# Four edits to the weight stage of a conditional residual kernel: a split in quarters, two low parts and a turn moved, one load behind stores

## The chip, the core and the metric

The kernel runs on one core of a Trainium2 chip. TensorE (PE) multiplies and transposes, with PEld as its weight loads, VectorE (DVE), ScalarE (ACT) and GpSimd (POOL) work element by element, and SyncE (SP) issues nearly all DMAs. Each engine has its own instruction stream, written out by hand here, and streams meet only in semaphore waits. The metric is the device time of one execution in microseconds (us).

## What is computed

```python
x: (128, 64, 1024) f32, weight: (1024, 1024), codebook: 128 values, rank-64 lora_A, lora_B
lora_delta = lora_B @ lora_A * (32.0 / 64)
cb = codebook / clip(max(abs(codebook)), 1e-8)
scale = exp(scale_log)                      # one per row and group of 128 columns
normalized = (weight + lora_delta) / scale
quantized = cb[searchsorted((cb[:-1] + cb[1:]) * 0.5, normalized)]
w = (quantized - normalized) + normalized
w_eff = w * scale + lora_delta
out = x + x @ w_eff.T
```

## The kernel before

The 1024 rows of the weight are eight **weight tiles** of 128 rows, t = 0 to 7. The 8192 rows of x are 32 **groups** of 256. All products are made of high and low parts: an array is rounded to a high part, the low part is the difference, and three products (high by high, low by high, high by low) are summed.

**What one weight tile passes through.** PE makes `lora_delta` for it (`make_delta`, L960), VectorE adds that to the loaded weight and divides by the scale (`add_delta` L525, `normalize` L531). Then the codebook value is chosen: ScalarE makes a mask for each of eight codebook steps (L809), and VectorE copies the step's value where the mask holds (`pick`, L576). A ninth, the rest, runs in a loop of one turn (`masks_rest` L819 and `pick_rest` L587; the value of L587 lies in SBUF as the mask does, that of L576 in PSUM). For the tiles 0 and 1 the first four steps are summed on PE instead (L1005). GpSimd then finishes the tile in five operations, each waiting for the one before (`finish`: L412, L414, L416, L421, L424); they begin when VectorE signals `picked`, and end with the tile's `w_eff`. The last tile, 7, is finished by VectorE itself (L633 to L644). PE turns `w_eff` into PSUM (`turn_w`, L977, eight transposes), ScalarE writes the high part (`hi_of_w`, L779), VectorE the low part (`lo_of_w`, L555), and only then may PE turn the next tile, as there is one buffer.

**The four resident groups of x.** VectorE transposes groups 0 to 3 (`prepare_x`, L471), ScalarE makes their high parts (L769), and GpSimd their low parts (`split_resident`, L402): groups 0 and 1 ahead of `finish(0)`, 2 behind `finish(1)`, 3 behind `finish(2)`.

**The units.** While weight tiles are still being made, PE multiplies the eight resident row tiles of x by the weight columns that are ready: b = 0 to 3 is a pair of weight tiles, and unit u = 8b + t is 24 products of 256 columns into one of three banks (L992). The units of b wait for `lo_of_w` of both tiles of the pair, so unit 8 waits for tile 3, unit 16 for tile 5, unit 24 for tile 7. Two tables, `turns_at` and `deltas_at`, set behind which unit PE turns a tile or makes a `lora_delta`; turns 2 to 7 stand behind units 3, 7, 11, 14, 19 and 21. ScalarE copies a finished unit out (`put_unit`, L785) into one of four slots; it needs the slot's earlier store to have landed, and PE needs the copy of unit u - 3 before unit u. SyncE stores unit after unit (`store_units`, L304), with loads of further x groups between (`next_x`, L289). `next_x(RES)` to `next_x(RES + STD + 1)` load groups 4 to 7; group 4 overwrites inputs of the `lora_delta` products, so its load waits for the last of those (`delta_made`).

**After the units.** Groups 4 and 5 follow as four tiles of 512 columns, while VectorE and ScalarE prepare weight sums; then a loop over the other 26 groups uses seven products per group in place of eight (`multiply`, L1048 to L1050). From unit 22 on PE has work without a gap to the end.

**VectorE's order around the change**, for each tile t of 2 to 7: picks 1 and 2, a transpose of x if t is 2 or 3, picks 3 and 4, `next_tile` (L525, L531 for tile t + 1), for t = 4 and 6 `lo_of_w(t - 2)`, pick 5, for t = 2 `lo_of_w(0)`, picks 6 and 7, for t = 2 `lo_of_w(1)`, pick 8, for t = 4 and 6 `lo_of_w(t - 1)`, and the rest. Behind the last tile: L633, L635, L637, `lo_of_w(6)`, L642, L644, the transpose of group 4, `lo_of_w(7)`.

**ScalarE's order at the end of the stage:** put of unit 19, `hi_of_w(6)`, puts of 20 and 21, `hi_of_w(7)`, puts of 22 and 23.

Of the kernel before, what the change touches and what calls it, by code (L numbers as in the profile page):

```python
# [17 lines left out]
ALU = mybir.AluOpType  # L18
ACT = mybir.ActivationFunctionType
AX = mybir.AxisListType  # L20
F32 = mybir.dt.float32
# [13 lines left out]
def cond_residual_kernel(nc, x, codebook, weight, scale_log, lora_a, lora_b, out):  # L35
# [7 lines left out]
    C = I // P  # L43
# [27 lines left out]
    with ExitStack() as ctx:  # L71
# [6 lines left out]
        def sem(name):  # L78
            return ctx.enter_context(nc.semaphore(name))
# [6 lines left out]
        def at(name, shape, kb, dt=F32):  # L86
            return nc.alloc_sbuf_tensor_at(name, shape, dt, offset=base + kb * KB)
# [3 lines left out]
        x_hi = [at(f"x_hi{r}", [P, C, GR], 64 + 16 * r, F32R) for r in range(RES)]  # L91
        x_lo = [at(f"x_lo{r}", [P, C, GR], 72 + 16 * r, F32R) for r in range(RES)]
# [110 lines left out]
        xlo_ready = sem("xlo_ready")  # L203
# [14 lines left out]
        UNITS = NB * RT  # L218
# [7 lines left out]
        def y_unit(u):  # L226
            return y_out[:, 0, u % 4 * OB:(u % 4 + 1) * OB]

        def w_cols(w, t):
            return w[:, :, t // 4, :, t % 4 * P:(t % 4 + 1) * P]  # L230

        def turned_w():
            return p_turn[:].rearrange("p (a c) n -> p a c n", a=2)
# [15 lines left out]
        def turned_x(g):  # L249
            return x_t1[:] if g == 1 else x_t[:]  # L250
# [28 lines left out]
        @block.sync  # L279
        def _(sp):  # L280
            def load_early(g):
                dst = x_raw[:, 1] if g % 2 else x_even[:]
                for a in range(Q):
                    sp.dma_start(dst[32 * a:32 * a + 32], xg[g, a]).then_inc(x_in[g % 2], 16)

            def load_x(g, slot):
                for a in range(Q):
                    src = xg[g, a] if isinstance(g, int) else xg[bass.ds(g, 1), a].rearrange("g j b k -> (g j) b k")
                    sp.dma_start(x_raw[32 * a:32 * a + 32, slot], src).then_inc(x_in[slot], 16)  # L289

            def load_w(t):
                if t >= 3:
                    sp.wait_ge(q_back, t - 2)
                sp.dma_start(w_raw[:, t % 3], wt[t]).then_inc(w_in[t % 3], 16)

            def next_x(g):
                sp.wait_ge(xt_ready, g - 1)
                load_x(g, g % 2)

            def store_units(first, last):  # L300
                for u in range(first, last):
                    sp.wait_ge(y_ready, u + 1)
                    t, b = u % RT, u // RT
                    sp.dma_start(og[t][:, b * OB:(b + 1) * OB], y_unit(u)).then_inc(unit_gone[u % 4], 16)  # L304

            sp.dma_start(b_sb, lb).then_inc(b_in, 16)
            sp.dma_start(a_sb[:], lora_a).then_inc(a_in, 16)
            load_w(0)
            load_early(0)
            load_w(1)  # L310
            load_early(1)
            load_w(2)
            sp.wait_ge(xt_ready, 1)
            load_early(2)
            load_w(3)
            sp.wait_ge(xt_ready, 2)
            load_early(3)
            load_w(4)
            load_w(5)
            store_units(0, 5)  # L320
            load_w(6)
            store_units(5, 9)
            load_w(7)
            store_units(9, 16)
            sp.wait_ge(delta_made, OT)
            next_x(RES)
            next_x(RES + 1)
            store_units(16, UNITS - 4)
            next_x(RES + STD)
            store_units(UNITS - 4, UNITS)  # L330
            next_x(RES + STD + 1)

            for t in range(2 * STD):
                sp.wait_ge(y_ready, UNITS + t + 1)
                sp.dma_start(og[RT + t], y_out[:, t % 2]).then_inc(y_gone[t % 2], 16)

            def turn(n, last):
                for i in range(2):
                    if not last:
                        sp.wait_ge(turned, n * 4 + 2 * i + 2)  # L340
                        load_x(n * 2 + (RES + STD + i + 2), i)
                    for h, wants in ((1, 4), (0, 6)):
                        row = n * 4 + (2 * (RES + STD + i) + h)
                        dst = og[row] if isinstance(n, int) else og[bass.ds(row, 1)].rearrange("t p o -> (t p) o")
                        if h == 0:
                            sp.wait_ge(c11_copied, n * 2 + (i + 1))
                            sp.nop(nofuse=True)
                        sp.wait_ge(merged, n * 12 + (6 * i + wants))
                        sp.dma_start(dst, y_out[:, h]).then_inc(y_gone[h], 16)

            turns = SG // 2
            with sp.Fori(0, turns - 1) as n:
                turn(n, False)
            turn(turns - 1, True)
            for i in range(2):
                sp.wait_ge(y_gone[i], 16 * (STD + SG))

        @block.gpsimd
        def _(pool):
# [39 lines left out]

            def split_resident(g):  # L400
                pool.wait_ge(xhi_ready, g + 1)
                pool.tensor_tensor(x_lo[g][:], turned_x(g), x_hi[g][:].bitcast(F32),  # L402
                                   ALU.subtract).then_inc(xlo_ready, 1)

            def finish(t):

# [46 lines left out]
        def _(dve):  # L453
# [8 lines left out]
            def prepare_x(g):  # L462

                dve.wait_ge(x_in[g % 2], 64 * (g // 2 + 1))
                if g >= 2:
                    dve.wait_ge(xhi_ready, g if g > 2 else 1)
                    dve.wait_ge(xlo_ready, g if g > 2 else 1)
                raw = x_even[:] if g < RES and g % 2 == 0 else x_raw[:, g % 2]
                src = raw.rearrange("p b (c i) -> p b c i", i=32)
                dst = turned_x(g).rearrange("p c (b j) -> p b c j", j=32)  # L470
                dve.transpose(dst, src).then_inc(xt_ready, 1)  # L471
# [81 lines left out]
            def lo_of_w(t):  # L553
                dve.wait_ge(whi_ready, t + 1)
                dve.tensor_tensor(w_cols(w_lo, t), turned_w(), w_cols(w_hi, t).bitcast(F32),  # L555
                                  ALU.subtract).then_inc(wlo_ready, 1)
# [10 lines left out]
            def pick(t, first, last):  # L567
                q = q_of(t)[:]
                for k in range(first, last + 1):
                    j = k - summed_pieces(t)  # L570
                    if j == 1:
                        dve.wait_ge(wq_set, t + 1)
                    else:
                        dve.wait_ge(piece_done, copied(t) + j - 1)
                    dve.wait_ge(mask_made, copied(t) + j)
                    dve.copy_predicated(q, mask[:, (t + k - 1) % 4].bitcast(U16),  # L576
                                        lists[:, NCB + k:NCB + k + 1].broadcast_to([P, I])).then_inc(piece_done, 1)
# [12 lines left out]
            def rest_of(t):  # L590
                pick_rest(t)
                dve.wait_ge(rest_done, rest(more, t + 1, 0))
                dve.nop(nofuse=True).then_inc(picked, 1)  # L593

            def next_tile(t):
                add_delta(t + 1)
                normalize(t + 1)
# [11 lines left out]
            for t in range(SUMMED_TILES, OT):  # L609
                pick(t, 1, 2)  # L610
                if t < RES:
                    prepare_x(t)
                pick(t, 3, 4)
                if t < OT - 1:
                    next_tile(t)
                if t in (4, 6):
                    lo_of_w(t - 2)
                pick(t, 5, 5)
                if t == 2:
                    lo_of_w(0)  # L620
                pick(t, 6, 7)
                if t == 2:
                    lo_of_w(1)
                pick(t, FIXED, FIXED)
                if t in (4, 6):
                    lo_of_w(t - 1)
                rest_of(t)

            dg, one = diagonal(OT - 1)
# [133 lines left out]
        def _(act):  # L763
# [58 lines left out]
            def put_units(first, last):  # L822
                for u in range(first, last):
                    put_unit(u)
# [14 lines left out]
            for k in range(SUMMED):  # L839
                for part in range(3):  # L840
                    ins = act.activation(step_w[:, part, k], ident[:], ACT.Copy, scale=rise_parts[:, part, k:k + 1])
# [33 lines left out]
                    put_unit(puts_at[t][FIXED + 1])  # L875
            put_unit(19)
            hi_of_w(OT - 2)
            put_units(20, 22)
            hi_of_w(OT - 1)
            put_units(22, 24)  # L880

            def hi_of_t(i, made):
                act.wait_ge(t_made[i], made)
# [62 lines left out]
        def _(pe):  # L946
# [3 lines left out]
            for t in range(OT):  # L950
                ins = pe.transpose(pb[:, t * P:(t + 1) * P], b_sb[:, t], ident[:])
# [62 lines left out]
            turn_w(0)  # L1014
            turn_w(1)
            pe.wait_ge(wq_set, SUMMED_TILES)
            turns_at = {3: 2, 7: 3, 11: 4, 14: 5, 19: 6, 21: 7}
            deltas_at = {0: 4, 5: 5, 8: 6, 12: 7}
            for b in range(NB):
                pe.wait_ge(wlo_ready, 2 * b + 2)  # L1020
# [109 lines left out]
```

## Time and profile before

| | |
|---|---|
| median of three runs | 734.74 us (734.31 to 735.18) |
| the profiled execution | 735.82 us |
| its span, first to last instruction | 734.0 us |
| PE busy | 684.8 us, 93% |
| DVE busy | 458.4 us, 62% |
| ACT busy | 260.0 us, 35% |
| POOL busy | 226.8 us, 31% |
| mean granted TensorE clock | 0.969 |

Times inside the trace count from the span's start. The execution lasts 1.82 us longer than the span. A timeline row gives start, duration, engine, line, operation, output from inputs, count and, in brackets, the idle time of the engine ahead of it with the instruction whose end ended it. The granted clock is a share of 2.4 GHz: 1.00 is 2.4 GHz and 0.50 is 1.2 GHz. Shares of the whole span say little here, as the first 160 us and the rest have different limits.

### The profile page before, as it was taken

The page shows a single profiled execution, that of the slowest core. Times are in us where ns is not written, and L with a number is a line of the kernel's source. Part 1 is how long each engine was busy: PE and PEld are TensorE (multiplying, and loading weights), DVE is VectorE, ACT ScalarE, POOL GpSimd, SP SyncE. Part 2 cuts the span into 40 slices and gives each one's busy share as a digit, 9 for nine tenths or more (in the row PEclk, how much of TensorE's full clock was granted, in tenths as well). Part 3 has the DMA queues.
Part 4 walks back from the last instruction along what each step waited for, and adds up shares of the span by engine and source line. Part 5 has one row for each costly group of instructions (what it writes and reads, how often), then busy time and mean ns, then how long its engine had stood idle before and what let it go on. Part 6 is the DMA issues. An engine that isn't in the chain of part 4 may idle for free.

```text
span 734.0 us, 9728 instructions
## 1 busy us (share of the span) xinstructions
PE 684.8 (93%) x3298; PEld 566.1 (77%) x3298; DVE 458.4 (62%) x497; ACT 260.0 (35%) x340; POOL 226.8 (31%) x172
## 2 busy tenths in 40 slices
PE   3923979989999999999999999999999999999997
PEld 1312968989988888888888888888888888888886
DVE  5999998987943555555555555555555555555542
ACT  2866888833332222222222222222222222222210
POOL 3296866520021222222222222222222222222210
PEclk9965989999999999999999999999999999999999
DMA  9431111161611334433334444434334344333311
GB/s 193 99 83 33 58 59 57 45 143 45 144 58 58 106 100 110 115 103 100 111 114 114 114 114 114 114 114 114 114 114 114 114 113 114 102 112 92 95 58 57
DMA packets 50068, 72.19 MB, mean 98 GB/s; under 512 B 4672, under 2 KB 41664, under 8 KB 50048
## 3 DMA queue, kind: packets, MB, share of 16 engines
q1 hardware_dynamic: 48864, 71.84, 35.2%
q10 hardware_dynamic: 1184, 0.10, 0.1%
q8 instruction: 11, 0.18, 0.1%
q14 instruction: 9, 0.07, 0.0%
HBM read 38.37 MB, written 33.55 MB: 98 GB/s over the span
## 4 chain that ended last, share of the span: by engine, by line
PE 82%; DVE 10%; issue 3%; ACT 2%; DMA 1%; POOL 1%; DVEq 0%; ACTq 0%
PE acc L992 13%; PE p_delta L1048 10%; PE p_delta L1050 10%; PE p_delta L1049 10%; PE acc L1048 6%; PE p_turn L1048 6%; PE acc L1050 6%; PE p_turn L1050 6%; PE p_turn L1049 6%; PE acc L1049 6%; DVE w_q L576 5%; DVE w_q L587 1%; ACT mask L809 1%; PE p_delta L960 1%; DMA s_log<-in_L_cond_scale_log_dram 1%
## 5 line engine op out<-in xcount | busy, mean ns | idle before, releaser
L440 POOL TENSOR_TENSOR op_f_s<-op_f_a,op_f_b 128x512 f32<-128x512 f32 x26 | 33.6, 1291 | 409.6 <-DVE op_f_b L692 409.6
L894 ACT CAST op_hi_a<-op_f_a 128x1024 fp32r<-128x1024 f32 x26 | 27.4, 1052 | 273.0 <-DVE op_f_a L692 273.0
L992 PE MATMUL acc<-w_hi,x_hi 128*128 128x256 f32 (+1 forms) x320 | 95.7, 315 | 8.1 <-DVE w_lo L555 5.7
L992 PE MATMUL acc<-w_lo,x_hi 128*128 128x256 f32 (+1 forms) x320 | 94.3, 311 | 0.0
L992 PE MATMUL acc<-w_hi,x_lo 128*128 128x256 f32 (+1 forms) x320 | 94.2, 311 | 0.0
L1048 PE MATMUL p_delta<-w_hi,op_hi_a 128*128 128x512 f32 x208 | 80.9, 389 | 0.0
L1049 PE MATMUL p_delta<-w_lo,op_hi_a 128*128 128x512 f32 x208 | 80.9, 389 | 0.0
L1050 PE MATMUL p_delta<-w_hi,op_lo_a 128*128 128x512 f32 x208 | 80.9, 389 | 0.0
L576 DVE COPY_PREDICATED w_q<-mask,acc 128x1024 f32<-128x1024 uint16 x56 | 74.4, 1328 | 2.7 <-DVE w_q L587 1.4
L992 PEld LDWEIGHTS acc<-w_hi,x_hi 128*128 128x128 f32 x320 | 63.4, 198 | 14.4 <-DVE w_lo L555 6.2
L697 DVE TENSOR_TENSOR op_lo_a<-op_f_a,op_hi_a 128x1024 fp32r<-128x1024 f32 x26 | 31.9, 1226 | 65.9 <-POOL op_f_s L446 65.9
L894 ACT CAST op_hi_s<-op_f_s 128x512 fp32r<-128x512 f32 x78 | 48.5, 622 | 52.8 <-POOL op_f_s L440 25.0
L992 PEld LDWEIGHTS acc<-w_lo,x_hi 128*128 128x128 f32 x320 | 63.5, 198 | 2.5
L992 PEld LDWEIGHTS acc<-w_hi,x_lo 128*128 128x128 f32 x320 | 63.4, 198 | 2.5
L701 DVE TENSOR_TENSOR y_out<-y_out,acc 128x512 f32<-128x512 f32 x52 | 35.8, 688 | 44.6 <-PE acc L1050 44.6
L809 ACT ACTIVATE mask<-w_raw,pieces 128x1024 bf16<-128x1024 f32 x56 | 61.6, 1149 | 1.6 <-DVEq L593 1.0
L701 DVE TENSOR_TENSOR u<-u,p_delta 128x512 f32<-128x512 f32 x26 | 17.9, 688 | 67.2 <-PE p_delta L1050 67.2
L697 DVE TENSOR_TENSOR op_lo_s<-op_f_s,op_hi_s 128x512 fp32r<-128x512 f32 x78 | 53.3, 685 | 0.0
L701 DVE TENSOR_TENSOR y_out<-u,p_turn 128x512 f32<-128x512 f32 x52 | 35.6, 684 | 19.5 <-PE p_turn L1050 19.5
L1050 PEld LDWEIGHTS p_delta<-w_hi,op_lo_a 128*128 128x128 f32 x208 | 39.0, 188 | 8.1
L1049 PEld LDWEIGHTS p_delta<-w_lo,op_hi_a 128*128 128x128 f32 x208 | 39.0, 188 | 8.1
L1048 PEld LDWEIGHTS p_delta<-w_hi,op_hi_a 128*128 128x128 f32 x208 | 39.0, 188 | 8.1
(139 smaller groups left out, 1528.5 us busy)
## 6 DMA issues: line engine op xcount, KB each, us to landing
x_raw<-in_x_dram SPq DMA_DIRECT2D x120, 256.0 KB, 5.3
out_dram<-y_out SPq DMA_DIRECT2D x56, 512.0 KB, 2.7
w_raw<-in_L_cond_weight_dram SPq DMA_DIRECT2D x8, 512.0 KB, 3.7
out_dram<-y_out SPq DMA_DIRECT2D x32, 128.0 KB, 1.9
x_even<-in_x_dram SPq DMA_DIRECT2D x8, 256.0 KB, 7.0
y_out<-in_L_cond_lora_B_dram SPq DMA_DIRECT2D x1, 256.0 KB, 4.5
a_sb<-in_L_cond_lora_A_dram SPq DMA_DIRECT2D x1, 256.0 KB, 7.1
y_out<-in_condB_codebook_dram ACTq DMA_DIRECT2D x1, 64.0 KB, 5.1
```

What stands on the lines that cost most here:

```text
L440: pool.tensor_tensor(s3, a11, s1, ALU.subtract).then_inc(s_made, 1)
L576: dve.copy_predicated(q, mask[:, (t + k - 1) % 4].bitcast(U16), lists[:, NCB + k:NCB + k + 1].broadcast_to([P, I])).then_inc(piece_done, 1)
L587: dve.copy_predicated(q, mask[:, (t + FIXED) % 4].bitcast(U16), value[:, 0:1].broadcast_to([P, I])).then_inc(rest_done, 1)
L697: dve.tensor_tensor(op_lo[k, i][:], op_f[k, i][:], op_hi[k, i][:].bitcast(F32), ALU.subtract).then_inc(op_lo_ready, 1)
L701: dve.tensor_tensor(out, a, b, op).then_inc(merged, 1)
L809: act.activation(mask[:, (t + k - 1) % 4], n, ACT.Relu, bias=pieces[:, 0, k:k + 1]).then_inc(mask_made, 1)
L894: act.copy(op_hi[k, i][:], op_f[k, i][:]).then_inc(op_hi_ready, 1)
L960: ins = pe.matmul(p_delta[:, k:k + H], b_t[:, t * P:(t + 1) * P], a_sb[:, k:k + H], start=True, stop=True)
L992: ins = pe.matmul(dst, xs, ws, start=first, stop=last)
L1048: pe.matmul(bank, xh[:, c], hi[:, c], start=opens and c == 0, stop=False, skip_group_check=not opens)
L1049: pe.matmul(bank, xh[:, c], lo[:, c], start=False, stop=False, skip_group_check=not opens)
L1050: ins = pe.matmul(bank, xl[:, c], hi[:, c], start=False, stop=c == KH - 1, skip_group_check=not opens)
```

## The change

Four things change, and no operation is dropped or added otherwise. `split_resident` issues four operations of 128x512 in place of one of 128x2048, and signals with the last. On VectorE, `lo_of_w(3)` and `lo_of_w(5)` go from behind pick 8 to between pick 7 and pick 8 of tiles 4 and 6. The turn of weight tile 7 goes from behind unit 21 to behind unit 22 on PE, and on ScalarE the put of unit 22 goes ahead of `hi_of_w(7)`. On SyncE the load of group 4 goes from behind the store of unit 15 to behind that of unit 12, and the load of group 5 from behind the load of group 4 to behind the store of unit 21.

```diff
--- before.py
+++ after.py
@@ -321,11 +321,12 @@
             load_w(6)
             store_units(5, 9)
             load_w(7)
-            store_units(9, 16)
+            store_units(9, 13)
             sp.wait_ge(delta_made, OT)
             next_x(RES)
+            store_units(13, 22)
             next_x(RES + 1)
-            store_units(16, UNITS - 4)
+            store_units(22, UNITS - 4)
             next_x(RES + STD)
             store_units(UNITS - 4, UNITS)
             next_x(RES + STD + 1)
@@ -399,8 +400,11 @@
 
             def split_resident(g):
                 pool.wait_ge(xhi_ready, g + 1)
-                pool.tensor_tensor(x_lo[g][:], turned_x(g), x_hi[g][:].bitcast(F32),
-                                   ALU.subtract).then_inc(xlo_ready, 1)
+                quarters = [slice(c, c + C // 4) for c in range(0, C, C // 4)]
+                for part in quarters:
+                    ins = pool.tensor_tensor(x_lo[g][:, part], turned_x(g)[:, part], x_hi[g][:, part].bitcast(F32),
+                                             ALU.subtract)
+                ins.then_inc(xlo_ready, 1)
 
             def finish(t):
 
@@ -619,11 +623,9 @@
                 if t == 2:
                     lo_of_w(0)
                 pick(t, 6, 7)
-                if t == 2:
-                    lo_of_w(1)
+                if t in (2, 4, 6):
+                    lo_of_w(t - 1)
                 pick(t, FIXED, FIXED)
-                if t in (4, 6):
-                    lo_of_w(t - 1)
                 rest_of(t)
 
             dg, one = diagonal(OT - 1)
@@ -875,9 +877,9 @@
                     put_unit(puts_at[t][FIXED + 1])
             put_unit(19)
             hi_of_w(OT - 2)
-            put_units(20, 22)
+            put_units(20, 23)
             hi_of_w(OT - 1)
-            put_units(22, 24)
+            put_units(23, 24)
 
             def hi_of_t(i, made):
                 act.wait_ge(t_made[i], made)
@@ -1014,7 +1016,7 @@
             turn_w(0)
             turn_w(1)
             pe.wait_ge(wq_set, SUMMED_TILES)
-            turns_at = {3: 2, 7: 3, 11: 4, 14: 5, 19: 6, 21: 7}
+            turns_at = {3: 2, 7: 3, 11: 4, 14: 5, 19: 6, 22: 7}
             deltas_at = {0: 4, 5: 5, 8: 6, 12: 7}
             for b in range(NB):
                 pe.wait_ge(wlo_ready, 2 * b + 2)
```

In VectorE's stream, tile 4 of the weight (w_q_63 holds it): before, pick 5 to pick 8 stand in a row, then the low part of tile 3, then the loop of the rest.

```order
L525 TENSOR_TENSOR w_raw<-w_raw,p_delta 128x1024
L531 TENSOR_TENSOR w_raw<-w_raw,acc 128x1024
L555 TENSOR_TENSOR w_lo<-p_turn,w_hi 128x2x4x128
L576 COPY_PREDICATED w_q_63<-mask,acc 128x1024 x4
L555 TENSOR_TENSOR w_lo<-p_turn,w_hi 128x2x4x128
L582 UNCONDITIONAL_BRANCH
L582 ISA
L585 ISA
L587 COPY_PREDICATED w_q_63<-mask,value 128x1024
```

The same place in the changed kernel, whose lines are numbered four higher:

```order
L529 TENSOR_TENSOR w_raw<-w_raw,p_delta 128x1024
L535 TENSOR_TENSOR w_raw<-w_raw,acc 128x1024
L559 TENSOR_TENSOR w_lo<-p_turn,w_hi 128x2x4x128
L580 COPY_PREDICATED w_q_63<-mask,acc 128x1024 x3
L559 TENSOR_TENSOR w_lo<-p_turn,w_hi 128x2x4x128
L580 COPY_PREDICATED w_q_63<-mask,acc 128x1024
L586 UNCONDITIONAL_BRANCH
L586 ISA
L589 ISA
L591 COPY_PREDICATED w_q_63<-mask,value 128x1024
```

The second low part has moved ahead of one pick, and the pick now stands directly in front of the loop. Tile 6 reads the same.

In PE's stream, the turn of weight tile 7: before, it stands between unit 21 (the last products with x_hi_53 and x_lo_57, group 2) and unit 22 (the first with x_hi_54, group 3).

```order
L992 MATMUL acc<-w_lo,x_hi_53 128x256
L992 MATMUL acc<-w_hi,x_lo_57 128x256
L977 MATMUL p_turn<-ident,w_eff 128x128 x8
L992 MATMUL acc<-w_hi,x_hi_54 128x256
L992 MATMUL acc<-w_lo,x_hi_54 128x256
L992 MATMUL acc<-w_hi,x_lo_58 128x256
```

The same turn in the changed kernel:

```order
L994 MATMUL acc<-w_lo,x_hi_54 128x256
L994 MATMUL acc<-w_hi,x_lo_58 128x256
L979 MATMUL p_turn<-ident,w_eff 128x128 x8
L994 MATMUL acc<-w_hi,x_hi_54 128x256
L994 MATMUL acc<-w_lo,x_hi_54 128x256
L994 MATMUL acc<-w_hi,x_lo_58 128x256
```

It now stands between units 22 and 23, both of group 3.

In SyncE's stream, from the load of weight tile 7 on, before (x7, x12 and x4 are stores of units, x8 the loads of two groups):

```order
L294 DMA w_raw<-in_L_cond_weight_dram 128x1024
L304 DMA out_dram<-y_out 128x256 x7
L289 DMA x_raw<-in_x_dram 32x8x256 x8
L304 DMA out_dram<-y_out 128x256 x12
L289 DMA x_raw<-in_x_dram 32x8x256 x4
L304 DMA out_dram<-y_out 128x256 x4
```

And in the changed kernel:

```order
L294 DMA w_raw<-in_L_cond_weight_dram 128x1024
L304 DMA out_dram<-y_out 128x256 x4
L289 DMA x_raw<-in_x_dram 32x8x256 x4
L304 DMA out_dram<-y_out 128x256 x9
L289 DMA x_raw<-in_x_dram 32x8x256 x4
L304 DMA out_dram<-y_out 128x256 x6
L289 DMA x_raw<-in_x_dram 32x8x256 x4
L304 DMA out_dram<-y_out 128x256 x4
```

The eight loads in a row have come apart: four stand three stores earlier, four stand nine stores behind them.

## Rows read from the trace of the kernel before

**Rows 1.** The chain that ended last: start us, duration us, engine, tile, line.

```profile
37.47 5.42 DVE w_q L587
...
51.42 2.04 DVE w_q L587
...
134.34 0.89 PE p_turn L977 x8
...
159.99 0.30 DVE w_eff L644
...
162.31 72.88 PE acc L992 x432
```

**Rows 2.** Timeline of GpSimd, from the first split to the last tile.

```profile
32.72 9.01 POOL L402 TENSOR_TENSOR x_lo<-x_t,x_hi 128x2048 fp32r<-128x2048 f32 x2 [16.12 <-ACT x_hi L769]
43.09 2.36 POOL L412 TENSOR_TENSOR w_q<-w_q,w_raw 128x1024 f32<-128x1024 f32 x1 [1.36 <-DVEq L593]
45.53 2.36 POOL L414 TENSOR_TENSOR w_q<-w_q,w_raw 128x1024 f32<-128x1024 f32 x1
...
49.94 2.35 POOL L421 TENSOR_TENSOR w_eff<-w_q,delta 128x1024 f32<-128x1024 f32 x1
52.37 1.35 POOL L424 TENSOR_TENSOR w_eff<-w_eff,ident 128x128 f32<-128x128 f32 x1
...
62.98 0.45 POOL L424 TENSOR_TENSOR w_eff<-w_eff,ident 128x128 f32<-128x128 f32 x1
...
133.33 0.46 POOL L424 TENSOR_TENSOR w_eff<-w_eff,ident 128x128 f32<-128x128 f32 x1
...
150.23 0.46 POOL L424 TENSOR_TENSOR w_eff<-w_eff,ident 128x128 f32<-128x128 f32 x1
```

**Rows 3.** Groups by line: shapes, count | busy us, mean ns | idle before.

```profile
L440 POOL TENSOR_TENSOR op_f_s<-op_f_a,op_f_b 128x512 f32<-128x512 f32 x26 | 33.6, 1291 | 409.6 <-DVE op_f_b L692 409.6
```

**Rows 4.** Timeline of VectorE, the places where the change touches it.

```profile
64.58 1.21 DVE L555 TENSOR_TENSOR w_lo<-p_turn,w_hi 128x1024 fp32r<-128x1024 f32 x1
...
104.99 1.21 DVE L555 TENSOR_TENSOR w_lo<-p_turn,w_hi 128x1024 fp32r<-128x1024 f32 x1
106.12 1.31 DVE L587 COPY_PREDICATED w_q<-mask,value 128x1024 f32<-128x1024 uint16 x1
...
114.02 1.22 DVE L525 TENSOR_TENSOR w_raw<-w_raw,p_delta 128x1024 f32<-128x1024 f32 x1 [0.95 <-PE p_delta L960]
...
122.43 1.34 DVE L587 COPY_PREDICATED w_q<-mask,value 128x1024 f32<-128x1024 uint16 x1 [0.58 <-DVE w_q L576]
...
163.39 1.23 DVE L555 TENSOR_TENSOR w_lo<-p_turn,w_hi 128x1024 fp32r<-128x1024 f32 x1 [0.88 <-ACT w_hi L779]
```

**Rows 5.** Timeline of PE: first product after a wait, and two turns.

```profile
106.25 0.58 PE L992 MATMUL acc<-w_hi,x_hi 128*128 128x256 f32 x1 [4.38 <-DVE w_lo L555]
...
139.44 0.39 PE L992 MATMUL acc<-w_hi,x_hi 128*128 128x256 f32 x1 [1.36 <-DVE w_lo L555]
...
151.05 1.04 PE L977 MATMUL p_turn<-ident,w_eff 128*128 128x128 f32 x8
...
160.34 1.97 PE L977 MATMUL p_turn<-ident,w_eff 128*128 128x128 f32 x8 [2.51 <-DVE w_eff L644]
```

**Rows 6.** Timeline of ScalarE: a high part, and puts of units 20 to 23.

```profile
101.91 1.01 ACT L779 CAST w_hi<-p_turn 128x1024 fp32r<-128x1024 f32 x1 [3.45 <-PE p_turn L977]
...
157.81 0.69 ACT L785 COPY y_out<-acc 128x256 f32<-128x256 f32 x2 [4.67 <-DMA out_dram<-y_out]
...
165.76 0.37 ACT L785 COPY y_out<-acc 128x256 f32<-128x256 f32 x1 [2.40 <-PE acc L992]
168.64 0.38 ACT L785 COPY y_out<-acc 128x256 f32<-128x256 f32 x1 [2.51 <-PE acc L992]
```

**Rows 7.** Busy time by stretch: length, five engines, clock, DMA share, GB/s.

```profile
160.00:163.00 3.00, 2.66 (x13) 2.66 (x14) 2.51 (x2) 0.65 (x1) 0.00 (x0) 0.50 0.00 0
```

**Rows 8.** Timeline of SyncE's queue: the eight loads of groups 4 and 5.

```profile
144.41 4.06 SPq L289 DMA_DIRECT2D x_raw<-in_x_dram  x8
```

## The prediction

> **What bounds the kernel now.** First the chain of work that ended last, in order of time. From 162.31 us to the end it lies on PE, 432 products of units in one piece and then the loop [rows 1]; nothing there is touched. What the change can win is the moment from which PE runs without a gap, and that is set by the weight stage. There the chain runs along VectorE's picks, and its oddest piece is one copy of 5.42 us, L587 of tile 0, whose sisters take 1.3; that of tile 1 takes 2.04 [rows 1]. Next I read GpSimd beside it. The two splits of x run from 32.72 to 41.73, so the second from about 37.23 (half of 9.01 later), just ahead of the copy's start at 37.47. The copy ends at 42.89, 1.16 us after the split. In tile 1 the copy ends at 53.45, 1.16 us after GpSimd's L421 (49.94 + 2.35 = 52.29), and GpSimd's small L424, issued at 52.37, takes 1.35 us where it else takes 0.45 [rows 2]. So L587 and a GpSimd operation exclude each other: the copy needs 1.16 us after the operation's end, and holds GpSimd up for 0.90.
>
> Last I read PE's waits. It idles 4.38 us ahead of unit 8 and 1.36 ahead of unit 16, both for a low part, and 2.51 ahead of turn 7, for the last w_eff. The turn behind that takes 1.97 us where turn 6 takes 1.04 [rows 5], and the granted clock is 0.50 in 160 to 163 [rows 7]: a fall to 1.2 GHz after the idle time, where the wait of 1.36 was followed by a product of 0.39 us, the one of 4.38 by one of 0.58.
>
> **The change, part by part.** Times are shifts against the trace of before.
>
> *The split in quarters.* Nothing shows four 128x512 splits without waits between. GpSimd's 128x512 subtraction in the loop takes 1.29 us [rows 3]; two splits overlap by 0.05 (2 x 4.56 - 9.01 is 0.1 at most), so I take 1.24 a quarter, 4.96 a split in place of 4.51; the ends are 1.13 (no price) and 1.40. The fourth quarter then ends at 32.72 + 3 x 1.24 + 1.29 = 37.73, behind the copy's request at 37.47. If the copy gets in there, it ends at 37.73 + 1.16 = 38.89, 4.0 us early. I take it that it does, because in tile 1 it got in ahead of an L424 that stood 0.08 us behind L421 [rows 2]. The Trainium skill (SBUF — State Buffer, Who interferes with whom) says that the pair of ports is held for the whole instruction and goes to whoever starts first; by it the copy would wait for one quarter, and the sum would be the one made here.
>
> GpSimd pays: 32.72 + 8 x 1.24 + 0.05 + 0.90 = 43.59, so `finish(0)` begins 0.56 later than at 43.09. The copy of tile 1 comes 4.0 early, at 47.43, and falls into L414 (45.53 + 0.56 + 2.36 = 48.45) [rows 2]; it ends at 49.61, 3.84 early, and costs GpSimd the same 0.90 as before. So tile 1's w_eff, ready at 62.98 + 0.45 = 63.43, comes at 63.99 [rows 2]. Before, PE's turn of tile 1 waited for tile 0's low part, done at 65.79 [rows 4]; that is now done at 61.95, and GpSimd is what is late next. The turn starts at 64.05, 1.9 early, and tile 1's high and low parts follow it as early; VectorE, 3.84 early until then, waits out the difference there. Of 4.0 us, 1.9 are left on VectorE, ScalarE and PE.
>
> *The low parts ahead of pick 8.* Tile 3's low part starts one pick (some 1.25) earlier: 104.99 - 1.25 - 1.9 = 101.84. Its high part is ready at 101.91 + 1.01 - 1.9 = 101.02 [rows 4, 6], so no new wait, with 0.8 us of cover; every us beyond that would cost VectorE one. Behind VectorE's wait there stand pick 8, the rest and then `picked`, on which GpSimd waits. Unit 8 starts 3.15 early, at 103.1; the idle time ahead of it is still 3.1 us, so I take nothing for the clock there. The price: in tile 4 the rest begins at once behind the low part, while a loop right behind a pick idles 0.58 [rows 4]. VectorE loses 0.65 at tile 4 and as much at tile 6, and stands at -1.25. In tile 5 it gets 0.95 back: there it waited for the `lora_delta` that PE makes behind unit 8 [rows 4], which now comes 3.15 early. VectorE stands at -2.2.
>
> Tile 5's w_eff is ready at 133.79 - 2.2 = 131.6 [rows 2]. PE, 3.15 early, reaches its turn at 134.34 - 3.15 = 131.2 [rows 1] and waits 0.4, so it is 2.7 early there. Unit 15 ended 1.36 ahead of 139.44 [rows 5] and ends at 135.4; tile 5's low part, ended at 139.4, ends 1.25 + 2.2 earlier, at 135.95. Unit 16 starts there, 3.5 early. Behind tile 6 VectorE is at -1.6.
>
> *The turn of tile 7 behind unit 22.* Tile 6's w_eff comes at 150.69 - 1.6 = 149.05 [rows 2]. PE is there at 151.05 - 3.5 = 147.55 [rows 5] and waits 1.5 us, a wait that is not there now. Then turn 6 (0.9 to the next product) and units 20 to 22, 2.88 each (168.64 - 165.76 [rows 6]): 149.1 + 0.9 + 8.64 = 158.6. The last w_eff is ready at 160.28 - 1.6 = 158.65 [rows 1]. So turn 7 finds no wait and the high clock, ends at 159.55, and unit 23 at 162.4. Tile 7's low part: the transpose of group 4 between it and w_eff is over 163.39 - 0.88 - 160.28 = 2.2 us behind w_eff [rows 4], so it starts at 160.9 and ends at 162.1, 0.3 us ahead of PE. Before, unit 23 ended at 168.64 [rows 6]. **That is 6.2 us.** In it are 2.5 of idle time, 1.45 of half clock (1.97 - 1.04 on the turn; unit 22 took 165.7 - 162.31 = 3.4 where 2.88 is usual), and some 2.2 of earlier start.
>
> *The loads.* They are what lets unit 23 run: the put of unit 20 waited 4.67 us for a store [rows 6] that was issued behind eight x loads, done only at 148.47 [rows 8], and unit 23 needs that put. With the store of unit 16 ahead of group 5 the put follows unit 20. The load of group 4 is issued at about 127 and needed at 158.6. Group 5's four loads, issued behind unit 21's store, stand ahead of the stores of units 22 to 27: their cover is weighed below.
>
> Behind unit 23 everything shifts together: the next copies on ScalarE and VectorE start from PE's units and from the low part of tile 7.
>
> **The sum.** 735.82 - 6.2 = 729.6 us for an execution like the profiled one; it lies 1.08 above the median, so 734.74 - 6.2 = 728.5. With a quarter of 1.13 the copy meets the fifth quarter and `finish(0)` begins 0.4 early in place of 0.56 late: 1 us more, 727.5. With 1.40 it begins 1.7 late: 1.1 less, 729.6.
>
> **Rivals.**
>
> *The copy doesn't get in between quarters.* For: two splits overlap by 0.05 us, so a quarter may be at work before the last one has let go, and no row shows VectorE stepping between two GpSimd operations without a wait; tile 1's L424 waited on a semaphore. The copy then waits for all eight, to 42.69, and everything is 0.95 late. VectorE stands at +1.6 behind tile 4, +0.65 behind tile 5, and +1.2 behind tile 6; the last w_eff comes at 161.5, turn 6 at 151.95, and units 20 to 22 end at 161.5 too. Unit 23 ends at 165.3: 3.3 us won, 731.4. The Trainium skill (GPSIMD Engine Reference, Instruction dispatch) says that an instruction's completion does not hold back the next one, whose cores begin as each gets free; by that rule this rival holds, and the time is the one just given.
>
> *The clock falls at the new wait ahead of turn 6.* That wait is 1.5 us; before, 1.36 left the clock up, 2.51 did not [rows 5]. The price is that of turn 7 and unit 22 now, 1.45, as PE's units have no slack there: 4.75 won, 730.0.
>
> *Slower: the stores behind group 5.* The put of unit 26 needs the store of unit 22, and PE needs that put for unit 29, at 162.4 + 5 x 2.88 = 176.8. The store is issued by about 161.5; the one behind eight loads took from 148.5 to 157.8, 9.3 us [rows 6, 8], behind four I expect half of it. It costs PE from 15 us on, and makes the kernel slower by over 0.2% (1.5 us, about what a measurement of this kernel can tell from no change) once it eats 6.2 + 1.5, at 23 us: 736.5 and up. Against: half the loads of before.
>
> **How the numbers follow.** Forecast 0.55 (728.5, own range 727.5 to 729.6); copy not let in 0.24 (731.4); clock 0.10 (730.0); stores 0.04 (736.5); 0.07 that another wait gives back all but 1.5 us. The range 727.4 to 731.9 holds the first three. Faster 0.89, same 0.07, slower 0.04.
>
> **What would show it.** Right: L587 of tile 0 at 1.4 to 1.5 us and L587 of tile 1 at about 2.2; turn 1 ended by GpSimd's L424; unit 8 3 us early with some 3.1 idle; turn 7 without idle time and at 1.04; a clock of 1.00 in that stretch; the put of unit 20 without a DMA wait. Wrong: L587 of tile 0 at over 5 us (no place between quarters), VectorE waiting for a high part ahead of pick 8, turn 6 at 1.97, or PE idle between units 24 and 31.

## The result and the profile after

The changed kernel takes 729.33 us (median of 6 runs, 727.26 to 729.81) where the kernel before, on the same chip, takes 734.5 (6 runs, 732.09 to 735.18): a ratio of 0.9936, with a 95% interval of 0.9919 to 0.9953. The profiled execution takes 729.62 us, its span is 727.8 where it was 734.0, its mean granted clock 0.973 where it was 0.969. The span is 6.2 us shorter, which is the sum of the prediction; the medians differ by 5.2, and in a second comparison on one chip (the tenth run below) by 3.6. The two ratios are nearly the same (0.9936 and 0.9938). The kernel before's 26 runs of another comparison explain the medians in part: 19 lie between 731.9 and 733.1 us with a granted clock of 0.972, 7 between 734.3 and 734.9 with 0.969, and its profiled execution (735.82, clock 0.969) goes with the upper ones.

Where the 6.2 us come from can be read along the rows that were shown of before. First GpSimd's timeline (start in us, duration, operation, in brackets the wait and what ended it):

```profile
32.66 10.94 POOL L405 TENSOR_TENSOR x_lo<-x_t,x_hi 128x512 fp32r<-128x512 f32 x8 [15.89 <-ACT x_hi L771]
43.55 2.37 POOL L416 TENSOR_TENSOR w_q<-w_q,w_raw 128x1024 f32<-128x1024 f32 x1
...
48.43 2.79 POOL L420 TENSOR_TENSOR w_q<-w_q,scale 128x1024 f32<-128x1024 f32 x1
...
63.47 0.45 POOL L428 TENSOR_TENSOR w_eff<-w_eff,ident 128x128 f32<-128x128 f32 x1
```

The split starts where it did (32.66; before 32.72 [rows 2]), and `finish(0)` begins at 43.55, as against a forecast of 43.59. The small operation that held 1.35 us before [rows 2] has gone back to 0.45, but L420 now takes 2.79. VectorE shows what became of the copy (L591; L559 writes a low part, L529 adds the `lora_delta`):

```profile
37.43 1.38 DVE L591 COPY_PREDICATED w_q<-mask,value 128x1024 f32<-128x1024 uint16 x1 [0.45 <-DVE w_q L580]
47.37 2.13 DVE L591 COPY_PREDICATED w_q<-mask,value 128x1024 f32<-128x1024 uint16 x1 [0.60 <-DVE w_q L580]
67.03 1.23 DVE L559 TENSOR_TENSOR w_lo<-p_turn,w_hi 128x1024 fp32r<-128x1024 f32 x1 [2.66 <-ACT w_hi L781]
...
104.74 1.33 DVE L591 COPY_PREDICATED w_q<-mask,value 128x1024 f32<-128x1024 uint16 x1 [0.58 <-DVE w_q L580]
111.63 1.20 DVE L529 TENSOR_TENSOR w_raw<-w_raw,p_delta 128x1024 f32<-128x1024 f32 x1
...
160.63 1.23 DVE L559 TENSOR_TENSOR w_lo<-p_turn,w_hi 128x1024 fp32r<-128x1024 f32 x1
```

The copy of tile 0 takes 1.38 us in place of 5.42 [rows 1]. Then VectorE waits 2.66 us for a high part, as GpSimd is what is late next. L529 of tile 5 starts without the wait of 0.95 that it had [rows 4]. The loop at tile 4 now idles 0.58 behind the pick, the price that was named. PE's timeline has the turns and the two units:

```profile
63.98 1.97 PE L979 MATMUL p_turn<-ident,w_eff 128*128 128x128 f32 x8 [7.75 <-POOL w_eff L428]
103.00 0.58 PE L994 MATMUL acc<-w_hi,x_hi 128*128 128x256 f32 x1 [3.04 <-DVE w_lo L559]
131.43 1.09 PE L979 MATMUL p_turn<-ident,w_eff 128*128 128x128 f32 x8 [0.47 <-POOL w_eff L428]
135.67 0.39 PE L994 MATMUL acc<-w_hi,x_hi 128*128 128x256 f32 x1 [0.28 <-DVE w_lo L559]
148.89 1.09 PE L979 MATMUL p_turn<-ident,w_eff 128*128 128x128 f32 x8 [1.45 <-POOL w_eff L428]
158.46 1.09 PE L979 MATMUL p_turn<-ident,w_eff 128*128 128x128 f32 x8
```

Turn 7 (the last line) has neither its idle time of 2.51 nor its 1.97 any more [rows 5]. ScalarE's puts of units 20, 22 and 23, the clock behind the turn (stretch, length, busy time of PE, PEld, DVE, ACT and POOL, granted clock, DMA share, GB/s) and the last link of the chain follow:

```profile
152.90 0.37 ACT L787 COPY y_out<-acc 128x256 f32<-128x256 f32 x1 [1.86 <-PE acc L994]
...
158.66 0.37 ACT L787 COPY y_out<-acc 128x256 f32<-128x256 f32 x1 [2.50 <-PE acc L994]
...
162.45 0.37 ACT L787 COPY y_out<-acc 128x256 f32<-128x256 f32 x1 [1.85 <-PE acc L994]
```

```profile
160.00:163.00 3.00, 3.00 (x28) 3.00 (x27) 2.95 (x3) 0.97 (x2) 0.00 (x0) 1.00 1.06 235
```

```profile
159.55 69.45 PE acc L994 x408
```

The put of unit 23, at 168.64 before [rows 6], stands at 162.45, and the clock is 1.00 where it was 0.50 [rows 7].

### The profile page after: what moved, and what is told of

Same layout as the page of the kernel before. It is cut to its first block, busy times and chain, and to the rows that moved or that the text cites. A ratio compares the mean times of both kernels' runs of the same rounds, so it can differ in the third digit from the quotient of the medians.

```text
span 727.8 us, 9740 instructions
## 1 busy us (share of the span) xinstructions
PE 682.8 (94%) x3298; PEld 564.1 (77%) x3298; DVE 454.1 (62%) x497; ACT 259.8 (36%) x340; POOL 229.8 (32%) x184
## 4 chain that ended last, share of the span: by engine, by line
PE 81%; POOL 7%; DVE 4%; ACT 4%; issue 2%; DMA 1%; ACTq 0%; DVEq 0%; POOLq 0%
PE acc L994 11%; PE p_delta L1050 10%; PE p_delta L1052 10%; PE p_delta L1051 10%; PE acc L1050 6%; PE p_turn L1050 6%; PE acc L1052 6%; PE p_turn L1052 6%; PE p_turn L1051 6%; PE acc L1051 6%; DVE w_q L580 2%; ACT mask L811 2%; POOL x_lo L405 1%; POOL w_eff L425 1%; POOL w_q L418 1%
```

## The experiments

Each run stands beside runs of the kernel before on the same chip. The ratio is an estimate with its own interval; the quotient of the two medians differs from it by up to 0.0013. The start of GpSimd's first split varies from one execution to the next (30.8 to 32.7 us, see the end), so beside the times the table has the span less that start, a figure of one execution, and what the run's theory (for the changed kernel the prediction) gives for it. Before it is 734.0 - 32.72 = 701.3.

The figure is free of the start where the splits lead up to turn 1, the turn of tile 1. That turn stands 33.20 to 33.22 us behind the split's start with whole splits (before, runs 2 and 7), and 31.31 to 31.33 in all seven executions with quarters. In runs 8, 9 and 12 it is VectorE that ends the wait ahead of turn 1, at 28.66, 29.27 and 28.81, so up to 0.6 us of what these three differ by comes from there.

| run | median us | before | ratio [95%] | span less split's start | by its theory |
|---|---|---|---|---|---|
| changed kernel | 729.33 | 734.5 | 0.9936 [0.9919, 0.9953] | 695.1 | 695.1 |
| 1 quarters only | 731.02 | 732.73 | 0.9973 [0.9961, 0.9985] | 698.5 | 699.4 |
| 2 all but quarters | 730.62 | 732.73 | 0.9972 [0.9961, 0.9983] | 697.0 | 697.0 |
| 3 low parts back | 727.54 | 732.73 | 0.9929 [0.9914, 0.9943] | 694.3 | 695.2 |
| 4 turn back | 732.59 | 732.73 | 0.9996 [0.9987, 1.0005] | 699.6 | 699.7 |
| 5 loads back | 728.92 | 732.6 | 0.9938 [0.9917, 0.9958] | 695.2 | 695.1 |
| 6 halves | 728.51 | 732.6 | 0.9931 [0.991, 0.9953] | 694.6 | 694.4 |
| 7 turn only | 729.94 | 732.6 | 0.9958 [0.9942, 0.9975] | 696.6 | 697.2 |
| 8 value from PSUM, on before | 728.97 | 732.73 | 0.995 [0.9934, 0.9966] | 694.3 | 696.6 |
| 9 value from PSUM, whole split | 725.95 | 732.73 | 0.9907 [0.9891, 0.9923] | 693.0 | 692.4 |
| 10 changed kernel again | 728.53 | 732.16 | 0.9938 [0.9919, 0.9957] | 695.2 | 695.3 |
| 11 low parts back again | 727.6 | 732.16 | 0.9929 [0.9911, 0.9947] | 694.3 | 694.4 to 695.2 |
| 12 as 9, low parts back | 725.26 | 732.16 | 0.9899 [0.988, 0.9918] | 691.7 | 692.0 to 693.0 |

Runs 1, 3, 7 and 8 come out 0.6 to 2.3 us below their theories. This fits two terms that the theories carried over from the kernel before: the wait of 0.95 us at tile 5, gone in runs 1, 3 and 8 and 0.45 in run 7, and in run 8 the half clock of 1.45 (points 4 and 6 below). Run 8's profiled execution is also the fastest of its six, 727.71 us. Run 9 is 0.6 above, as turn 1 stands at 29.27 and not at 28.59.

**The quarters.** Alone on the kernel before (run 1), and everything but them (run 2, where the split is one operation again). Run 1's diff:

```diff
-                pool.tensor_tensor(x_lo[g][:], turned_x(g), x_hi[g][:].bitcast(F32),
-                                   ALU.subtract).then_inc(xlo_ready, 1)
+                quarters = [slice(c, c + C // 4) for c in range(0, C, C // 4)]
+                for part in quarters:
...
+                ins.then_inc(xlo_ready, 1)
```

> The kernel before with the split of x in quarters and nothing else. Theory (the copy gets in between quarters; GpSimd's tile 1 then allows 1.9 us; the rest of the stage only shifts): the copy of tile 0 takes 1.4 us, that of tile 1 some 2.1, the turn of tile 1 starts at 64.0, the turn of tile 7 still waits 2.5 us and runs at half clock; span 732.1, 1.9 below 734.0. Rival (the gain of the whole change lies in the moved turn alone): the copy gets shorter but the span stays at 734.0. Rival (what the copy loses is lost for good): 4.0 us won, 730.0.

> The changed kernel with the split of x in one piece again. Theory: the copy of tile 0 takes 5.4 us again, everything up to tile 3 stands where it stood before the change, VectorE is at -0.3 behind tile 5 and +0.3 behind tile 6, unit 23 ends at 164.35; span 729.7, 1.9 above the changed kernel. Rival (the moved turn alone): span 727.8 as with the quarters.

They are worth 0.27% alone, and without them the rest is worth 0.28% in place of 0.62 to 0.64. In run 2 the copy beside whole splits ends 1.15 us after the second is over (41.47 against 40.32), as before:

```profile
31.29 9.03 POOL L403 TENSOR_TENSOR x_lo<-x_t,x_hi 128x2048 fp32r<-128x2048 f32 x2 [14.39 <-ACT x_hi L768]
```

```profile
37.19 4.28 DVE L588 COPY_PREDICATED w_q<-mask,value 128x1024 f32<-128x1024 uint16 x1 [0.45 <-DVE w_q L577]
```

Run 6 asks how fine the split must be:

```diff
-                quarters = [slice(c, c + C // 4) for c in range(0, C, C // 4)]
+                quarters = [slice(c, c + C // 2) for c in range(0, C, C // 2)]
```

> The changed kernel with the split of x in two operations of 128x1024 in place of four. Theory (a GpSimd operation excludes the copy for its whole length, and lets go at its end): the ends of the halves are at 34.97, 37.28 and 39.64, the copy asks at 37.43 and so waits for the third: it takes 3.35 us, in place of 1.38; tile 0's finish begins at 42.9 in place of 43.55, the turn of tile 1 at 63.3 in place of 63.98, because GpSimd pays fewer operation starts; span 727.1, 0.7 below the changed kernel. Rival (the copy shares the port at some lower rate, whatever the size of the pieces): the copy stays at 1.4 us, or takes about half way back to 5.4 with no tie to the ends of the halves. Rival (the sooner the copy, the better): span 2 us above the changed kernel.

Its timelines of VectorE, GpSimd and PE:

```profile
37.59 3.30 DVE L591 COPY_PREDICATED w_q<-mask,value 128x1024 f32<-128x1024 uint16 x1 [0.45 <-DVE w_q L580]
```

```profile
32.73 10.34 POOL L405 TENSOR_TENSOR x_lo<-x_t,x_hi 128x1024 fp32r<-128x1024 f32 x4 [15.94 <-ACT x_hi L771]
43.03 2.36 POOL L416 TENSOR_TENSOR w_q<-w_q,w_raw 128x1024 f32<-128x1024 f32 x1
```

```profile
63.47 1.97 PE L979 MATMUL p_turn<-ident,w_eff 128*128 128x128 f32 x8 [7.75 <-POOL w_eff L428]
```

The copy now waits for a half, and the turn starts 0.5 us earlier than with quarters all the same, because GpSimd is through its splits at 43.03 and not at 43.55. So shortening the copy below some 3.3 us wins nothing more; what GpSimd pays for each further piece counts. The two times can't be told apart (0.9931 and 0.9936 to 0.9938).

**Is it the value's place?** If copy and split exclude each other because the copy reads mask and value, both in SBUF, the value can be read from PSUM, where the picks have theirs. Run 8 makes that one edit on the kernel before; run 9 makes it on the changed kernel, with whole splits. The operand is a fixed entry of the list in PSUM, so the edit serves a loop of one turn and not one of more.

```diff
-                                        value[:, 0:1].broadcast_to([P, I])).then_inc(rest_done, 1)
+                                        lists[:, NCB + FIXED + 1:NCB + FIXED + 2].broadcast_to([P, I])).then_inc(rest_done, 1)
```

> The kernel before, except that the copy of the rest (L587) takes its value from the list in PSUM, as the picks do, in place of the one in SBUF; the ninth value is fixed in the instruction, which serves a loop of one turn as this codebook has it. Nothing is split or moved. Theory (two inputs in SBUF are what makes the copy and GpSimd exclude each other): the copies of tiles 0 and 1 take 1.33 us beside GpSimd's operations, GpSimd isn't held up either (L424 of tile 0 takes 0.45), tile 0's finish begins at 41.75, the turn of tile 1 at 61.2 in place of 65.94; span 729.3, 4.7 below 734.0, by this one operand. Rival (GpSimd's traffic slows any copy at that time): the copy of tile 0 stays at 5.4 us, span 734.

> The changed kernel with the split of x in one piece again and the value of the copy in PSUM as in the run beside it (a loop of one turn). Theory: no copy waits and GpSimd pays neither for quarters nor for the copies, the turn of tile 1 starts at 61.25 in place of 63.98, and all of that reaches the end: span 725.1, 2.7 below the changed kernel. Rival (something else is late next): span 727.8 or a little below.

Run 8 on VectorE, then on GpSimd, with the line numbers of before:

```profile
36.68 1.32 DVE L587 COPY_PREDICATED w_q<-mask,acc 128x1024 f32<-128x1024 uint16 x1 [0.45 <-DVE w_q L576]
...
46.56 1.30 DVE L587 COPY_PREDICATED w_q<-mask,acc 128x1024 f32<-128x1024 uint16 x1 [0.60 <-DVE w_q L576]
```

```profile
31.65 9.05 POOL L402 TENSOR_TENSOR x_lo<-x_t,x_hi 128x2048 fp32r<-128x2048 f32 x2 [14.81 <-ACT x_hi L769]
40.65 2.37 POOL L412 TENSOR_TENSOR w_q<-w_q,w_raw 128x1024 f32<-128x1024 f32 x1
...
49.96 0.46 POOL L424 TENSOR_TENSOR w_eff<-w_eff,ident 128x128 f32<-128x128 f32 x1
```

The copy runs in 1.32 us in the middle of a split of 4.5, and GpSimd loses nothing: L424 takes 0.46. One operand's place gives the old kernel 0.5%, with the old turn, where the quarters alone give 0.27 (another chip; the intervals just overlap). Run 9 differs from run 2 by that operand only: 4.67 us between medians on two chips, on both of which the kernel before has 732.73. Turn 1 of run 8 stands at 60.31, 28.66 behind the split's start; in the changed kernel it is 31.32 (63.98 - 32.66).

**The low parts.** Run 3 puts `lo_of_w(3)` and `lo_of_w(5)` back behind pick 8. Runs 10 and 11 repeat the changed kernel and run 3 side by side.

```diff
-                if t in (2, 4, 6):
-                    lo_of_w(t - 1)
+                if t == 2:
+                    lo_of_w(1)
                 pick(t, FIXED, FIXED)
+                if t in (4, 6):
+                    lo_of_w(t - 1)
```

> The changed kernel with the low parts of tiles 3 and 5 behind pick 8 again. Theory (what PE gains at units 8 and 16 VectorE loses at the loop, and PE's gain is waited out ahead of turn 6): PE idles 4.4 us ahead of unit 8 and 1.4 ahead of unit 16, turn 6 finds no wait, VectorE's last w_eff comes at 158.4; span 727.9, the same as the changed kernel within 0.3. Rival (each of PE's shorter waits counts): 1.25 to 2.5 us lost, span 729.0 to 730.3.

> The changed kernel itself, beside the next run on the same chip. Theory: VectorE's last w_eff decides, unit 8's clock comes back sooner or later from run to run without effect on it, since VectorE's wait for the lora_delta is gone either way; about 6 us below an execution of the kernel before of the same kind.

> The changed kernel with the low parts of tiles 3 and 5 behind pick 8 again, a second time, beside the changed kernel on the same chip. Theory (moved, they cost VectorE 0.6 us at each of two loops and give it back 0.95 at the wait for the lora_delta, which a high clock in unit 8 gives as well): never slower than the changed kernel, 0 to 0.8 us faster. Rival (PE's shorter waits count): 1.25 to 2.5 us slower.

Without the move the kernel is no slower: 727.60 beside 728.53 on one chip, with intervals that overlap, and 0.8 to 0.9 us less from the split's start, both times (turn 1 stands at 31.31 to 31.33 in all four executions). Run 11 on VectorE, the ninth pick and L529 of tiles 4 and 5:

```profile
102.39 1.30 DVE L591 COPY_PREDICATED w_q<-mask,value 128x1024 f32<-128x1024 uint16 x1
...
109.26 1.20 DVE L529 TENSOR_TENSOR w_raw<-w_raw,p_delta 128x1024 f32<-128x1024 f32 x1
```

The loop of tile 4 follows the low part at once, where the changed kernel pays 0.58. And L529 has no wait either: in this execution the 0.95 that the move was to win back is gone anyway. That is not so in every one (point 4 below).

**The turn.** Run 4 takes the turn back to unit 21 in the changed kernel, run 7 moves it alone in the kernel before (the diff is run 7's; run 4 is its reverse):

```diff
-            put_units(20, 22)
+            put_units(20, 23)
...
-            put_units(22, 24)
+            put_units(23, 24)
...
-            turns_at = {3: 2, 7: 3, 11: 4, 14: 5, 19: 6, 21: 7}
+            turns_at = {3: 2, 7: 3, 11: 4, 14: 5, 19: 6, 22: 7}
```

> The changed kernel with the turn of tile 7 behind unit 21 again, and the put of unit 22 behind the high part. Theory: PE idles 2.9 us ahead of turn 7, the turn takes 1.97 at half clock, unit 22 3.4; only VectorE's 1.6 us are left: span 732.4, 4.6 above the changed kernel. Rival (only the idle time counts, the clock and the unit come free): span 730.7.

> The kernel before with only the turn of tile 7 moved behind unit 22 and the put of unit 22 ahead of its high part. Theory: PE fills its wait of 2.5 us with unit 22, turn 7 starts at 160.7 without idle time and at the high clock, unit 23 ends at 164.5 in place of 168.6: span 729.9, 4.1 below 734.0. Rival (the loads behind which the put of unit 20 waits, until 157.8, hold unit 23 up): span 732 and up.

This is the largest edit. Alone it gives 0.42%, and without it nothing can be measured of the other three together (0.9996), although the quarters alone gain 0.27% with the old turn. Between runs 1 and 4, on one chip, lie 1.57 us; they differ by the low parts and the loads, and in the traces shown also by turn 7, 1.09 us in run 1 and 1.97 in run 4. How the 1.57 divide was not tried. PE's timeline of run 4, then of run 7:

```profile
156.97 1.97 PE L979 MATMUL p_turn<-ident,w_eff 128*128 128x128 f32 x8 [2.75 <-DVE w_eff L646]
```

```profile
158.56 1.04 PE L977 MATMUL p_turn<-ident,w_eff 128*128 128x128 f32 x8
```

With the turn in front of unit 22 PE comes too early for w_eff and waits 2.75, and the turn takes 1.97. One unit later it finds w_eff ready.

**The loads.** Run 5 puts the x loads back behind the store of unit 15 as they were:

```diff
-            store_units(9, 13)
+            store_units(9, 16)
             sp.wait_ge(delta_made, OT)
             next_x(RES)
-            store_units(13, 22)
             next_x(RES + 1)
-            store_units(22, UNITS - 4)
+            store_units(16, UNITS - 4)
```

> The changed kernel with the loads of x groups 4 and 5 behind the store of unit 15 again. The prediction said that the moved loads are what lets unit 23 run. By that, the put of unit 20 waits for the store of unit 16 until beyond 159.5 and unit 23 starts late: span above 728.5. Theory (the same rows counted again): the put of unit 15 is 2.7 us early, so the eight loads are issued from 141 to 145, the store of unit 16 lands 9 us behind them at about 155, the put of unit 20 at 155 instead of 152.9, and unit 23 wants it only at 159.5: the move is hidden, span 727.8.

ScalarE's puts of units 20 and 23 in it:

```profile
154.20 0.37 ACT L786 COPY y_out<-acc 128x256 f32<-128x256 f32 x1 [3.62 <-DMA out_dram<-y_out]
...
162.01 0.37 ACT L786 COPY y_out<-acc 128x256 f32<-128x256 f32 x1 [1.86 <-PE acc L993]
```

The put of unit 20 waits 3.62 us for the DMA again, and unit 23 ends no later for it. At 0.9938 this edit is worth nothing that can be measured.

**The best version.** Run 12 is run 9 with the low parts back, so the turn and the loads of the change are left, and the operand in PSUM:

> The version with the whole split, the moved turn and loads and the copy's value in PSUM (a loop of one turn), with the two low parts behind pick 8 again. Theory (as in the run beside it): 0 to 1 us below the 725.95 that this version took with the low parts moved, and the fastest of all here. Rival: 1.25 us and more above it.

At 0.9899 it is the fastest here: 725.26 us where the changed kernel, on the same chip, takes 728.53.

## Why the prediction was right, and where it was not

1. **The split in quarters: right.** VectorE gets in between two GpSimd operations that follow each other without a wait, and then needs 1.15 to 1.17 us, counted from the end of the operation that it waits for (41.73 to 42.88 beside whole splits, 39.74 to 40.89 beside halves, 37.65 to 38.81 beside quarters). The copy takes 5.41 beside whole splits, 3.30 beside halves, 1.38 beside quarters, and 1.32 when its value lies in PSUM. The rival by which it is not let in is refuted. The Trainium skill (SBUF — State Buffer, Who interferes with whom) says that a VectorE operation with two inputs in SBUF contends with a GpSimd operation that reads SBUF, and that the one holding the shared ports keeps them for its whole operation: these four numbers agree. The Trainium skill's other rule named ahead (GPSIMD Engine Reference, Instruction dispatch), that an instruction's completion does not hold back the next GpSimd instruction, did not keep VectorE out: in the changed kernel the copy got in behind the fourth of eight quarters.
2. **GpSimd late next: right.** Turn 1 was forecast for 64.05 and starts at 63.98, ended by GpSimd's L428; VectorE waits 2.66, where its lead of 3.84 - 1.9 and the wait of 0.6 that it had before come to 2.5.
3. **Units 8 and 16: right in time.** Unit 8 at 103.00 (103.1 forecast) with 3.04 idle, turn 5 with a wait of 0.47 (0.4), unit 16 at 135.67 (135.95).
4. **The low parts: right for this execution, and a sum not made.** The prediction priced both sides, 0.65 lost at tiles 4 and 6 and 0.95 gained at tile 5, inside one shift of the whole change and never summed the edit alone. The gain goes with the clock. With the low parts behind pick 8, VectorE waits 0.95 at tile 5 where the granted clock of the 6 us from unit 8's start is 0.50 (before), 0.45 where it is 0.60 (run 7), and nothing where it is 0.72 to 0.76 (runs 1, 3, 8, 11 and 12). With the low parts moved it waits for nothing even at 0.51 to 0.52 (the changed kernel, runs 2, 5 and 10). So where the clock comes back early the edit only costs, by runs 3 and 11 0.8 to 0.9 us, where an idle time of 0.58 at each of tiles 4 and 6 would come to 1.16. At tile 4 it is seen directly (0.58 beside none). No trace shows the changed kernel with the low parts back and a low clock there.
5. **The turn: right in place and time.** Turn 6 waits 1.45 (1.5 forecast) and takes 1.09, so the rival of a clock that falls there did not come about; turn 7 has no wait, and unit 23 is put at 162.45 (162.4 forecast for its end). Runs 4 and 7 show that this edit carries the largest part of the result.
6. **The half clock, 1.45 us: not a constant.** It was taken from one execution. In run 1, still with the old turn, a wait of 2.53 is followed by a turn of 1.09, and the low level comes only behind it, a clock of 0.61 from 156 to 160 us; in run 8 one of 2.52 by 1.09 and a clock of 1.00. What the edit takes away is therefore 2.5 us of idle time, and up to 1.45 on top.

```profile
155.83 1.09 PE L980 MATMUL p_turn<-ident,w_eff 128*128 128x128 f32 x8 [2.53 <-DVE w_eff L647]
```

```profile
156.00:160.00 4.00, 4.00 (x24) 4.00 (x24) 3.96 (x3) 1.01 (x1) 0.00 (x0) 0.61 0.00 0
```

```profile
153.66 1.09 PE L977 MATMUL p_turn<-ident,w_eff 128*128 128x128 f32 x8 [2.52 <-DVE w_eff L644]
```

```profile
153.00:156.00 3.00, 2.34 (x20) 2.34 (x21) 2.96 (x4) 1.01 (x1) 0.00 (x0) 1.00 0.06 22
```

(Run 1's turn and window, then run 8's.)

7. **The loads: the step that failed.** "They are what lets unit 23 run" is refuted by run 5. The wait for the store is there, but the put of unit 20 comes at 154.20 with it, early enough for a unit 23 that PE begins at 158.85, behind turn 7. The rows at hand would have shown it: before, the puts of units 20 and 21 are over at 157.81 + 0.69 = 158.5 [rows 6], even without any shift ahead of the 159.55 at which unit 23 was to start. Nothing was lost by it, as the slower rival (stores behind group 5) did not come about either.
8. **The time: 729.33 where 728.5 was forecast,** inside the forecast's own range. The 6.2 us hold exactly for two like executions, with splits that start at 32.72 and 32.66; for the medians they are 1.0 to 2.6 too much. The prediction took the profiled execution's offset of 1.08 to its median as the same for both kernels, and the changed kernel's is 0.29 (729.62 - 729.33). There is luck in the median forecast: its base of 734.74 comes from three runs of 734.31 to 735.18, and from the medians of 732.16 to 732.73 that the kernel before has in the later comparisons the same 6.2 us would have led to 726.0 to 726.5.

Open: the value in PSUM for a loop of more than one turn wasn't tried, and there is no trace of the kernel before at one of its shorter times (731.9 to 733.1 us) to be compared.

## What to carry to other kernels

When an operation on VectorE takes several times what its sisters take, lay GpSimd's timeline beside it, and look first at where its operands lie: moving one operand to PSUM beat cutting GpSimd's work into pieces, and costs GpSimd nothing. A wait just ahead of a long gapless stretch of PE is worth looking at early: taking it away was the largest of the four edits (0.42% alone), and without it the other three together gave nothing that can be measured, though the quarters and the operand did gain alone with the old turn (0.27 and 0.5%). Sum each edit of a bundle alone, too: the loads were worth nothing that can be measured, the low parts cost 0.8 to 0.9 us in two pairs of executions, and the bundle's right total hid it.

## What was not expected of the hardware

**The clock after equal idle time differs between executions.** Unit 8 follows an idle time of 4.38 us in the kernel before and in run 8. In the 6 us from its start the granted clock is 0.50 in the first and 0.72 in the second:

```profile
106.25:112.25 6.00, 6.00 (x25) 5.69 (x26) 5.67 (x5) 5.59 (x8) 4.61 (x2) 0.50 0.01 4
```

```profile
100.63:106.63 6.00, 6.00 (x28) 5.09 (x28) 5.67 (x5) 6.00 (x8) 4.62 (x2) 0.72 0.02 4
```

In the changed kernel and in run 6 it follows one of 3.04 us, and the clock is 0.52 and 0.76:

```profile
103.00:109.00 6.00, 6.00 (x25) 5.62 (x26) 5.15 (x4) 6.00 (x7) 2.71 (x2) 0.52 0.08 26
```

```profile
102.46:108.46 6.00, 6.00 (x28) 4.84 (x28) 5.16 (x4) 6.00 (x7) 2.70 (x2) 0.76 0.08 26
```

The higher clock goes with 28 products in the window in place of 25. In all the traces of this case it lies between 0.50 and 0.76 behind waits of 4.35 to 4.42 us, and between 0.51 and 0.76 behind waits of 3.04 to 3.08, so the length of the wait doesn't tell them apart. Why the 2.4 GHz level comes back sooner in some is open.

**The same 24 products ahead of the first split take 7.79 us or 6.46.** The changed kernel, then run 1:

```profile
21.85 7.79 PE L1007 MATMUL acc<-step_mask,step_w 128*128 128x512 bf16 x24
```

```profile
21.48 6.46 PE L1008 MATMUL acc<-step_mask,step_w 128*128 128x512 bf16 x24
```

With the shorter one the split starts 1.5 us earlier (31.13 in run 1), and the copy of tile 1 meets another GpSimd operation at another moment: 2.85 to 2.90 us in runs 1, 3, 4 and 11, 2.13 in the changed kernel.
